# One-expert MoE stages: first expert copied behind the first look-up, each later look-up spread over three turns

## The chip, the cores and the metric

One core of one Trainium2 chip runs the whole program. The metric is the device time of one execution in microseconds (us); lower is better. Engine names are those of the profile: PE (matmul) with PEld (its weight load), DVE (vector), ACT (scalar), POOL (GpSimd, which issues the indirect DMAs) and SP (which issues the plain DMAs).

## The reference, cut to what matters

The program is six stages over 16 x 256 = 4096 tokens of 128 numbers, each adding to `x`: a routed MoE, a gated attention, the routed MoE again, a one-expert MoE, a retention, and the one-expert MoE again. The change touches only the one-expert MoE, which runs twice (the fourth and the sixth stage):

```python
def _L1_ffn_ref(x, router_w, router_b, w1, b1, w2, b2, game_emb):   # E = 8 experts, I = 512
    expert_idx = jnp.argmax(jnp.einsum('bsh,he->bse', x, router_w) + router_b, axis=-1)
    out = jnp.zeros_like(x)
    for e in range(n_experts):
        mask = (expert_idx == e)[..., None]
        sel = x + 0.1 * game_emb[e]
        h = jax.nn.gelu(jnp.einsum('bsh,hi->bsi', sel, w1[e]) + b1[e], approximate=False)
        y = jnp.einsum('bsi,ih->bsh', h, w2[e]) + b2[e]
        out = jnp.where(mask, y, out)
    return out
x = x + 0.5 * _L1_ffn_ref(_layernorm(x, axis=-1), ...)
```

## The kernel before, in words

A one-expert stage (`top1_moe`) sorts the tokens by expert into 39 tiles of 128 slots, each tile owned by one expert, and computes each tile with its owner's weights only. There is no scheduler: each engine runs its own list of instructions in the order in which it is written, and engines wait for each other on semaphores.

The head of the stage normalises `x` (DVE), stores it to DRAM (`normed`), computes router logits (PE), counts, and derives for each tile-of-tokens-and-expert its rank and position. Then come the **look-ups**. Look-up `k` finds, for the 384 slots of tiles 3k to 3k+2, which token sits there. It goes back and forth between two engines:

- DVE `reach(k)`: two comparisons of 128x384 (L1540), made one look-up ahead.
- PE, four matmuls of 384 columns into `found_bank` (L1700, L1701).
- DVE `late` (L1546), then `reach(k+1)`.
- PE, nine matmuls of one column into `index_bank` (L1707, L1709).
- DVE `source`, `spare`, `target` (L1553 to L1557), which are the indices of the gather and of the scatter; it signals `slots`.

Before the change three look-ups (`LOOKS_EARLY`) run one after the other ahead of the loop. After them DVE computes `begun` (L1563), PE sums it, and DVE copies the **owners** of the 39 tiles (L1566); it scales the expert embeddings (L1570) and fetches the first three tiles' experts. `fetch(n)` reads the owner of tile n into a register (L1576) and copies that expert's up-weights, biases and embedding, 128x645 numbers, into one of four `current` buffers (L1581).

The loop has 39 turns. In turn n:

- PE: transposes gathered tile n+3 (L1724), multiplies tile n+2 with the up-weights (`up`, L1730), multiplies tile n with the down-weights (L1744). When n is a multiple of 3, the PE's half of look-up 3 + n/3 follows in one piece.
- DVE: `fetch(n+3)`; when n is a multiple of 3 the whole DVE half of that look-up; then the bias addition that makes `y` of tile n (L1591).
- ACT: adds the embedding of tile n+3 (L1620), GELU of tile n+2 (L1627).
- POOL: gathers tile n+5 from `normed` (L1472, an indirect DMA), then, when `y` of tile n is there, scatters it to `token_out` (L1486). Six gathers are issued ahead of the loop, so gather n+5 stands in the list between scatter n-1 and scatter n, and the last gather (tile 38) just ahead of scatter 33.

After the loop SP loads the scattered rows back and DVE adds them to `x` (L1600).

Of the kernel before, what the change touches and what calls it, by code (L numbers as in the profile page):

```python
# [1358 lines left out]
def top1_moe(m, name, last):  # L1359

    nc, dram = m.nc, m.dram
    with stage(m, name, "top1_moe") as s:
# [66 lines left out]

        def beside(n):  # L1430

            look = LOOKS_EARLY + n // LOOK
            return (look,) if n % LOOK == 0 and look < LOOKS else ()

        with nc.Block() as block:
# [56 lines left out]
            def _(dve):  # L1492
# [49 lines left out]

                def look_up(k):

                    dve.wait_ge(found_summed, ONE + k + 1)
                    nc.vector.scalar_tensor_tensor(late[:, k % 2, :], found_bank, -float(LOOK * P * k), slot_number,  # L1546
                                                   ALU.add, ALU.is_lt).then_inc(late_ready, 1)
                    if k + 1 < LOOKS:
                        reach(k + 1)
                    dve.wait_ge(index_summed, ONE + k + 1)  # L1550
                    at = slice(LOOK * k, LOOK * k + LOOK)

                    nc.vector.tensor_scalar(source[:, at], index_bank, 1.0, None, ALU.mult)  # L1553
                    nc.vector.scalar_tensor_tensor(spare[:, k % 2, :], index_bank, float(TOKENS), m.c("slot_offset")[:, at],
                                                   ALU.is_ge, ALU.mult).then_inc(spare_ready, 1)
                    dve.wait_ge(spare_ready, ONE + k + 1)
                    nc.vector.tensor_tensor(target[:, at], index_bank, spare[:, k % 2, :], ALU.add).then_inc(slots, 1)  # L1557

                reach(0)
                for k in range(LOOKS_EARLY):  # L1560
                    look_up(k)
                for g in range(SETS1):
                    nc.vector.tensor_scalar(begun[:, g, :], m.c("count_ramp"), position[:, g:g + 1],  # L1563
                                            m.c("expert_first")[:, g:g + 1], ALU.is_ge, ALU.mult).then_inc(begun_ready, 1)
                dve.wait_ge(owner_summed, ONE + 1)
                nc.vector.tensor_scalar(owner[0:1, :], owner_bank, 1.0, None, ALU.mult).then_inc(owners_ready, 1)  # L1566
                dve.wait_ge(owners_ready, ONE + 1)

                dve.wait_ge(experts_loaded, ONE + 48)
                nc.vector.tensor_scalar(experts[:, :, EMB_AT], experts[:, :, EMB_AT], EMB_SCALE, None,  # L1570
                                        ALU.mult).then_inc(emb_scaled, 1)
                dve.wait_ge(emb_scaled, ONE + 1)

# [10 lines left out]
                def turn(n):  # L1584
                    if n + 3 < SLOT_TILES:
                        fetch(n + 3)
                    for k in beside(n):
                        look_up(k)
                    dve.wait_ge(y_free, ONE + 1 + n)
                    dve.wait_ge(y_summed, ONE + n + 1)  # L1590
                    nc.vector.tensor_tensor(y[:, n % RING, :], y_banks[n % 2], current[:, n % RING, B2_AT:W2_AT],  # L1591
                                            ALU.add).then_inc(y_ready, 1)

                for n in range(3):
                    fetch(n)
                for n in range(SLOT_TILES):
# [45 lines left out]
            def _(pe):  # L1642
# [51 lines left out]

                def look_up(k):

                    pe.wait_ge(reached_ready, ONE + SETS1 * (k + 1))
                    pe.wait_ge(slots, ONE + k)
                    for g in range(SETS1):
                        nc.tensor.matmul(found_bank, rank_steps[:, g, :], reached[:, k % 2, g, :], start=(g == 0), stop=False)  # L1700
                        last = nc.tensor.matmul(found_bank, pad_steps[:, g, :], reached[:, k % 2, g, :], start=False,  # L1701
                                                stop=(g == SETS1 - 1))
                    last.then_inc(found_summed, 1)
                    pe.wait_ge(late_ready, ONE + k + 1)
                    for u in range(LOOK):
# [5 lines left out]
                    last.then_inc(index_summed, 1)  # L1711

                pe.wait_ge(ranks_ready, ONE + 1)
                for k in range(LOOKS_EARLY):
                    look_up(k)
                pe.wait_ge(begun_ready, ONE + SETS1)
                for g in range(SETS1):
                    last = nc.tensor.matmul(owner_bank, m.ones_bf[:, 0:1], begun[:, g, :], start=(g == 0), stop=(g == SETS1 - 1))
                last.then_inc(owner_summed, 1)

                def transpose(n):

                    pe.wait_ge(gathered[n % XRING], 16 * (n // XRING) + 16)
                    nc.tensor.transpose(xst_banks[n % 2], xs[:, n % XRING, :], m.c("identity")).then_inc(xst_summed, 1)  # L1724
# [9 lines left out]
                def turn(n):  # L1734
# [12 lines left out]
                    last.then_inc(y_summed, 1)  # L1747
                    for k in beside(n):
                        look_up(k)

                for n in range(3):
                    if n == 2:
                        pe.wait_ge(xst_ready, ONE + 1)
                    transpose(n)
                pe.wait_ge(owners_ready, ONE + 1)
                pe.wait_ge(experts_loaded, ONE + 48)
                for n in range(2):
                    up(n)
                for n in range(SLOT_TILES):
# [210 lines left out]
```

## Time and profile before

| | us |
|---|---|
| median of 3 runs | 1209.06 |
| lowest and highest run | 1205.55, 1213.02 |
| profiled execution, its own time | 1210.65 |
| its span in the profile | 1208.9 |
| first look-up's `reach(0)` to first scatter, fourth stage | 824.39 to 846.44 |
| first scatter to scatter 33, fourth stage | 846.44 to 943.92 |
| first look-up's `reach(0)` to first scatter, sixth stage | 1060.05 to 1081.86 |
| first scatter to scatter 33, sixth stage | 1081.86 to 1178.30 |

Times inside the profile count from the start of the span. A row of the timeline gives start, duration, engine, line, operation, what is written and read, and in square brackets the idle time of the engine before it and what ended it. A row of the table of stretches gives, for each engine, busy microseconds and the number of instructions, then the clock granted to TensorE as a share of 2.4 GHz, and the DMA share.

### The profile page before, as it was taken

How to read it: one execution, taken by the hardware profiler on the slowest of the kernel's cores; microseconds unless marked ns; L12 is line 12 of the kernel's file. 1: busy time of each engine (PE TensorE's matmuls, PEld its weight loads, DVE VectorE, ACT ScalarE, POOL GpSimd, SP SyncE). 2: the span in 40 equal slices, each digit the busy share in tenths (PEclk: the TensorE clock that was granted, in tenths of full speed). 3: DMA queues.
4: the chain of work that ended last, by engine and by line, in shares of the span. 5: the costliest groups of instructions: out<-in, count | busy, mean ns of one | idle time of the engine just before them, and what ended most of it. 6: DMA issues, size and time to landing. Idle time of an engine off the chain costs nothing. (4 is left out here: it accounts for less than half of the span.)

```text
span 1208.9 us, 24383 instructions
## 1 busy us (share of the span) xinstructions
PE 809.3 (67%) x8708; PEld 639.4 (53%) x8708; DVE 568.1 (47%) x1809; ACT 351.6 (29%) x891; POOL 596.0 (49%) x586
## 2 busy tenths in 40 slices
PE   2556767606789999566567667155888469768882
PEld 2445656504456666455346455154776347647772
DVE  7643421246546666587343312364443356444432
ACT  2211211105923333323112211022444234224441
POOL 0378888840046767102788888401666300036671
PEclk9999976757879999685559967655999879569996
DMA  7943333370000000029533333752111300601125
GB/s 234 230 105 47 47 46 46 43 159 12 1 2 1 0 0 1 2 93 227 138 45 47 48 47 41 148 165 91 43 47 45 96 8 0 224 25 45 45 47 155
DMA packets 115842, 86.01 MB, mean 71 GB/s; under 512 B 17778, under 2 KB 106100, under 8 KB 115124
## 3 DMA queue, kind: packets, MB, share of 16 engines
q1 hardware_dynamic: 86196, 55.89, 16.6%
q0 software_dynamic: 29568, 29.12, 14.4%
q8 instruction: 43, 0.70, 0.3%
q14 instruction: 35, 0.29, 0.1%
HBM read 50.70 MB, written 34.28 MB: 70 GB/s over the span
## 5 line engine op out<-in xcount | busy, mean ns | idle before, releaser
L841 POOL DMA_INDIRECT sum<-s_y,s_index x128 | 204.8, 1600 | 39.0 <-issue 35.4
L1472 POOL DMA_INDIRECT s_xs<-normed,s_source x78 | 76.9, 986 | 187.8 <-DVE s_target L1557 164.7
L820 POOL DMA_INDIRECT s_got<-dispatch,s_index x128 | 127.0, 993 | 49.3 <-issue 35.6
L1486 POOL DMA_INDIRECT token_out<-s_y,s_target x78 | 77.0, 987 | 74.7 <-DVE s_y L1591 59.5
L572 DVE TENSOR_TENSOR s_y<-banks,s_weight 128x512 f32<-128x512 f32 x32 | 22.1, 691 | 150.9 <-POOLq L838 130.1
L1627 ACT ACTIVATE s_h_t<-banks,s_current 128x128 f32<-128x128 f32 x312 | 88.9, 372 | 7.9 <-PE banks L1730 7.6
L1744 PE MATMUL banks<-s_experts,s_h_t 128*128 x624 | 85.9, 280 | 2.9 <-DVE s_y L1591 2.7
L1730 PE MATMUL banks<-s_xs_t,s_current 128*128 128x128 f32 x624 | 87.3, 286 | 0.5 <-ACT s_xs_t L1620 0.5
L1730 PEld LDWEIGHTS banks<-s_xs_t,s_current 128*128 128x128 f32 x624 | 81.4, 203 | 5.0 <-ACT s_xs_t L1620 5.0
L1744 PEld LDWEIGHTS banks<-s_experts,s_h_t 128*128 128x128 f32 x624 | 75.7, 191 | 6.7 <-issue 4.7
L743 PE MATMUL banks<-s_gate_up,s_got_t 128*128 128x128 f32 x256 | 56.9, 392 | 22.0 <-ACT s_got_t L638 22.0
L752 PE MATMUL banks<-s_xn_t,s_shared_in 128*128 128x256 f32 x256 | 71.2, 428 | 0.0
L940 POOL TENSOR_TENSOR s_gates<-s_z,const 128x512 f32<-128x512 f32 x32 | 33.5, 1048 | 74.0 <-DVE s_z L1015 74.0
L1620 ACT ACTIVATE s_xs_t<-banks,s_current 128x128 f32<-128x128 f32 x78 | 28.7, 368 | 134.9 <-DVE s_current L1581 129.4
L743 PEld LDWEIGHTS banks<-s_gate_up,s_got_t 128*128 128x128 f32 x256 | 48.5, 283 | 32.8 <-ACT s_got_t L638 32.8
L1581 DVE TENSOR_SCALAR s_current<-s_experts 128x645 f32 x78 | 39.6, 508 | 45.3 <-DVE s_y L1591 17.0
L752 PEld LDWEIGHTS banks<-s_xn_t,s_shared_in 128*128 128x128 f32 x256 | 55.1, 227 | 7.9
L640 ACT ACTIVATE s_g_act<-s_g_min 128x256 f32<-128x256 f32 x32 | 13.3, 416 | 143.1 <-DVE s_g_min L555 143.1
L762 PE MATMUL banks<-s_shared_out,s_hidden 128*128 128x128 f32 x256 | 45.0, 333 | 13.2 <-DVE s_hidden L585 13.2
L294 DVE TENSOR_SCALAR s_xn<-x_all,s_ln_mean,s_ln_rstd 128x128 f32<-128x128 f32 (+1 forms) x192 | 50.7, 340 | 1.5 <-DMA s_router_b<-in_L_ffn_router_b 0.6
L762 PEld LDWEIGHTS banks<-s_shared_out,s_hidden 128*128 128x128 f32 x256 | 41.3, 244 | 16.7 <-DVE s_hidden L585 16.4
L1591 DVE TENSOR_TENSOR s_y<-banks,s_current 128x128 f32<-128x128 f32 x78 | 22.7, 291 | 51.0 <-PE banks L1744 51.0
(276 smaller groups left out, 1825.5 us busy)
## 6 DMA issues: line engine op xcount, KB each, us to landing
sum<-zeros SPq DMA_DIRECT2D x4, 2048.0 KB, 13.1
s_experts<-in_L_ffn_in SPq DMA_DIRECT2D x2, 2068.0 KB, 9.5
s_gate_up<-in_L_ffn_gate_up SPq DMA_DIRECT2D x2, 2048.0 KB, 8.7
dispatch<-s_xn SPq DMA_DIRECT2D x8, 512.0 KB, 8.6
s_down<-in_L_ffn_down SPq DMA_DIRECT2D x4, 1024.0 KB, 11.4
s_xn<-sum SPq DMA_DIRECT2D x8, 512.0 KB, 6.4
s_xn_t<-sum SPq DMA_DIRECT2D x8, 512.0 KB, 6.9
normed<-s_xn SPq DMA_DIRECT2D x8, 512.0 KB, 3.8
```

Of the source, the lines that this page charges most:

```text
L294: return self.nc.vector.tensor_scalar(out, self.m.x[:, tile, :], self.mean[:, at], self.rstd[:, at], ALU.subtract, ALU.mult)
L743: last = nc.tensor.matmul(gu_bank[:, k, :], got_t[:, P * k:P * k + P], gate_up[:, 2 * n + k // HALVES, :], start=True, stop=True)
L752: last = nc.tensor.matmul(bank[:, c, :], shared_in[:, at + P * c:at + P * c + P], xn_t[:, UNIT * P * k:UNIT * P * k + UNIT * P], start=Tru ...
L762: last = nc.tensor.matmul(shared_bank[:, H * u:H * u + H], hidden[:, c, P * u:P * u + P], shared_out[:, c, :], start=(c == 0), stop=(c == ...
L820: pool.indirect_dma_start(got[:, step % RING, n % GROUP, :], None, dispatch, bass.IndirectOffsetOnAxis(ap=index[:, n:n + 1], axis=0)).then ...
L841: pool.indirect_dma_start(sums[expert % 2], bass.IndirectOffsetOnAxis(ap=index[:, c:c + 1], axis=0), y[:, step % 2, c % GROUP, :], None, c ...
L1472: pool.indirect_dma_start(xs[:, n % XRING, :], None, normed, bass.IndirectOffsetOnAxis(ap=source[:, n:n + 1], axis=0)).then_inc(gathered[n ...
L1486: pool.indirect_dma_start(dram["token_out"], bass.IndirectOffsetOnAxis(ap=target[:, n:n + 1], axis=0), y[:, n % RING, :], None).then_inc(r ...
L1581: nc.vector.tensor_scalar(current[:, n % RING, :], experts[:, e, 0:W2_AT], 1.0, None, ALU.mult).then_inc(current_ready, 1)
L1627: last = nc.scalar.activation(h_t[:, n % RING, P * c:P * c + P], up_banks[n % UP_RING][:, P * c:P * c + P], ACT.Gelu, bias=current[:, n % ...
L1730: last = nc.tensor.matmul(up_banks[n % UP_RING][:, P * c:P * c + P], current[:, n % RING, P * c:P * c + P], xs_t[:, n % RING, :], start=Tr ...
L1744: last = nc.tensor.matmul(y_banks[n % 2], h_t[:, n % RING, P * c:P * c + P], experts[:, e, W2_AT + H * c:W2_AT + H * c + H], start=(c == 0 ...
```

## The change

Two things are reordered; no instruction is added or taken away.

1. Ahead of the loop, the owners are computed during the first look-up: `begun` and the owner sum stand beside `compare(0)`, the owner copy ahead of `place(0)`, the scaling and `fetch(0)` right behind it. `fetch(1)` and `fetch(2)` stand between the halves of looks 1 and 2. On PE the first transposes and `up(0)` stand between the parts of looks 1 and 2.
2. In the loop a look-up is cut in three. PE's `find` follows the down-matmuls of turn n = 0 mod 3. DVE's `compare` stands in turn 1 mod 3, ahead of `y`; PE's `add_up` follows that turn's down-matmuls. DVE's `place` stands in turn 2 mod 3, ahead of `y`.

```diff
-        def beside(n):
+        def beside(n, part):
             look = LOOKS_EARLY + n // LOOK
-            return (look,) if n % LOOK == 0 and look < LOOKS else ()
+            return (look,) if n % LOOK == part and look < LOOKS else ()
...
-                def look_up(k):
+                def compare(k):
                     dve.wait_ge(found_summed, ONE + k + 1)
                     nc.vector.scalar_tensor_tensor(late[:, k % 2, :], found_bank, -float(LOOK * P * k), slot_number,
                                                    ALU.add, ALU.is_lt).then_inc(late_ready, 1)
                     if k + 1 < LOOKS:
                         reach(k + 1)
+
+                def place(k):
+
                     dve.wait_ge(index_summed, ONE + k + 1)
...
-                    for k in beside(n):
-                        look_up(k)
+                    for k in beside(n, 1):
+                        compare(k)
+                    for k in beside(n, 2):
+                        place(k)
                     dve.wait_ge(y_free, ONE + 1 + n)
...
+                reach(0)
+                for g in range(SETS1):
+                    nc.vector.tensor_scalar(begun[:, g, :], m.c("count_ramp"), position[:, g:g + 1],
+                                            m.c("expert_first")[:, g:g + 1], ALU.is_ge, ALU.mult).then_inc(begun_ready, 1)
+                compare(0)
+                dve.wait_ge(owner_summed, ONE + 1)
+                nc.vector.tensor_scalar(owner[0:1, :], owner_bank, 1.0, None, ALU.mult).then_inc(owners_ready, 1)
+                place(0)
+                dve.wait_ge(experts_loaded, ONE + 48)
+                nc.vector.tensor_scalar(experts[:, :, EMB_AT], experts[:, :, EMB_AT], EMB_SCALE, None,
+                                        ALU.mult).then_inc(emb_scaled, 1)
+                dve.wait_ge(owners_ready, ONE + 1)
+                dve.wait_ge(emb_scaled, ONE + 1)
+                fetch(0)
+                compare(1)
+                fetch(1)
+                place(1)
+                fetch(2)
+                compare(2)
+                place(2)
                 for n in range(SLOT_TILES):
                     turn(n)
...
-                    for k in beside(n):
-                        look_up(k)
-
-                for n in range(3):
-                    if n == 2:
-                        pe.wait_ge(xst_ready, ONE + 1)
-                    transpose(n)
+                    for k in beside(n, 0):
+                        find(k)
+                    for k in beside(n, 1):
+                        add_up(k)
+
+                pe.wait_ge(ranks_ready, ONE + 1)
+                find(0)
+                pe.wait_ge(begun_ready, ONE + SETS1)
+                for g in range(SETS1):
+                    last = nc.tensor.matmul(owner_bank, m.ones_bf[:, 0:1], begun[:, g, :], start=(g == 0), stop=(g == SETS1 - 1))
+                last.then_inc(owner_summed, 1)
+                add_up(0)
+                find(1)
+                add_up(1)
+                transpose(0)
+                find(2)
+                transpose(1)
+                up(0)
+                add_up(2)
+                transpose(2)
                 pe.wait_ge(owners_ready, ONE + 1)
                 pe.wait_ge(experts_loaded, ONE + 48)
-                for n in range(2):
-                    up(n)
+                up(1)
```

`find(k)` is the old look-up's four matmuls with their two waits, `add_up(k)` its nine matmuls with the wait for `late`; `compare` and `place` are its two DVE halves.

## Rows read from the trace of the kernel before

**Rows 1.** Table of stretches: loops from scatter 0 to 33; their look-up-free ends.
```profile
846.44:943.92 97.48, 79.72 (x672) 68.78 (x672) 38.98 (x118) 47.17 (x165) 65.40 (x67) 1.00 0.17 45
1081.86:1178.30 96.44, 79.80 (x672) 68.69 (x672) 38.77 (x118) 47.08 (x165) 65.30 (x67) 1.00 0.17 46
927.92:943.92 16.00, 11.95 (x97) 10.89 (x96) 5.06 (x12) 8.66 (x30) 11.95 (x13) 1.00 0.23 47
1162.67:1178.30 15.63, 12.10 (x97) 10.90 (x96) 4.93 (x12) 8.69 (x30) 11.97 (x13) 1.00 0.23 47
```

**Rows 2.** Timeline, fourth stage, the look-up of turn 15.
```profile
888.43 0.10 PEld L1700 LDWEIGHTS banks<-s_reached,s_rank_steps 128*128 128x128 bf16 x1
...
889.40 0.56 DVE L1546 SCALAR_TENSOR_TENSOR s_late<-banks,const 128x384 bf16<-128x384 f32 x1 [1.93 <-PE banks L1701]
889.87 0.74 DVE L1540 TENSOR_SCALAR s_reached<-const,s_shifted 128x384 bf16<-128x384 f32 x2
...
890.86 0.29 DVE L1591 TENSOR_TENSOR s_y<-banks,s_current 128x128 f32<-128x128 f32 x1
891.43 0.97 POOL L1486 DMA_INDIRECT token_out<-s_y,s_target  x1 [1.71 <-DVE s_y L1591]
```

**Rows 3.** Timeline, fourth stage, looks 1 and 2 up to the first `y`.
```profile
829.88 0.56 DVE L1546 SCALAR_TENSOR_TENSOR s_late<-banks,const 128x384 bf16<-128x384 f32 x1 [1.62 <-PE banks L1701]
...
833.10 0.56 DVE L1546 SCALAR_TENSOR_TENSOR s_late<-banks,const 128x384 bf16<-128x384 f32 x1 [1.62 <-PE banks L1701]
...
835.55 0.18 DVE L1566 TENSOR_SCALAR s_owner<-banks 1x39 int32<-1x39 f32 x1 [0.32 <-PE banks L1718]
835.77 0.17 DVE L1570 TENSOR_SCALAR s_experts<-s_experts 128x8 f32<-128x8 f32 x1
837.00 0.50 DVE L1581 TENSOR_SCALAR s_current<-s_experts 128x645 f32 x1 [1.06 <-issue]
...
838.03 3.52 PEld L1730 LDWEIGHTS banks<-s_xs_t,s_current 128*128 128x128 f32 x16
...
842.66 1.06 PE L1744 MATMUL banks<-s_experts,s_h_t 128*128 x8
...
845.87 0.29 DVE L1591 TENSOR_TENSOR s_y<-banks,s_current 128x128 f32<-128x128 f32 x1
```

**Rows 4.** Table of stretches, the microsecond in which the granted clock rises.
```profile
841.00:842.00 1.00, 1.00 (x8) 1.00 (x8) 0.00 (x0) 0.47 (x3) 0.00 (x0) 0.67 0.00 0
```

**Rows 5.** The last expert load (L1447), fourth stage: its issue, and the line's time to landing.
```profile
808.49 3.83 SPq L1447 DMA_DIRECT2D s_experts<-in_L_ffn_w  x1
...
DMA to landing us min/median/max: 14.6/14.7/14.8
```

**Rows 6.** Timeline, sixth stage, turns 31 to 33, which have no look-up.
```profile
1171.70 0.97 POOL L1472 DMA_INDIRECT s_xs<-normed,s_source  x1 [0.30 <-issue]
1172.82 0.50 DVE L1581 TENSOR_SCALAR s_current<-s_experts 128x645 f32 x1 [0.57 <-DVE s_y L1591]
1172.97 1.20 POOL L1486 DMA_INDIRECT token_out<-s_y,s_target  x1 [0.30 <-issue]
...
1174.95 0.29 DVE L1591 TENSOR_TENSOR s_y<-banks,s_current 128x128 f32<-128x128 f32 x1 [1.63 <-PE banks L1744]
1175.28 0.33 PE L1724 MATMUL banks<-const,s_xs 128*128 128x128 f32 x1 [0.44 <-DMA s_xs<-normed,s_source]
...
1177.51 0.29 DVE L1591 TENSOR_TENSOR s_y<-banks,s_current 128x128 f32<-128x128 f32 x1 [1.19 <-PE banks L1744]
...
1178.30 0.98 POOL L1486 DMA_INDIRECT token_out<-s_y,s_target  x1 [0.30 <-issue]
```

**Rows 7.** Timeline, fourth stage, a `reach` and a gather at the same time.
```profile
830.36 0.79 DVE L1540 TENSOR_SCALAR s_reached<-const,s_shifted 128x384 bf16<-128x384 f32 x2
...
830.42 0.99 POOL L1472 DMA_INDIRECT s_xs<-normed,s_source  x1 [0.30 <-issue]
```

**Rows 8.** All 78 gathers (L1472), issue to landing: shortest, median, longest.
```profile
DMA to landing us min/median/max: 2.5/2.6/3.9
```

More of the change, by code:

```diff
@@ L1557, in look_up @@
                     nc.vector.tensor_tensor(target[:, at], index_bank, spare[:, k % 2, :], ALU.add).then_inc(slots, 1)
-                reach(0)
-                for k in range(LOOKS_EARLY):
-                    look_up(k)
[L1562 to L1572, printed above, removed]
                 def fetch(n):
@@ L1592, in turn @@
                                             ALU.add).then_inc(y_ready, 1)
-                for n in range(3):
-                    fetch(n)
+                reach(0)
[18 more added lines that the diff above has]
+                place(2)
                 for n in range(SLOT_TILES):
@@ L1693, in _, with find @@
                                  stop=True).then_inc(position_summed, 1)
-                def look_up(k):
+                def find(k):
                     pe.wait_ge(reached_ready, ONE + SETS1 * (k + 1))
@@ L1703, in look_up, with add_up @@
                     last.then_inc(found_summed, 1)
+                def add_up(k):
                     pe.wait_ge(late_ready, ONE + k + 1)
@@ L1711, in look_up @@
                     last.then_inc(index_summed, 1)
[L1713 to L1719, printed above, removed]
                 def transpose(n):
@@ L1747, in turn @@
                     last.then_inc(y_summed, 1)
-                    for k in beside(n):
-                        look_up(k)
-                for n in range(3):
-                    if n == 2:
-                        pe.wait_ge(xst_ready, ONE + 1)
-                    transpose(n)
+                    for k in beside(n, 0):
[17 more added lines that the diff above has]
+                transpose(2)
                 pe.wait_ge(owners_ready, ONE + 1)
                 pe.wait_ge(experts_loaded, ONE + 48)
-                for n in range(2):
-                    up(n)
+                up(1)
                 for n in range(SLOT_TILES):
```

## The prediction

> **What bounds the kernel now.** I first read the chain that ended last, to see which engine each stretch of the two one-expert stages hangs on, then the timeline of POOL alone, then all engines around one look-up. The chain runs in the loops from one POOL transfer to the next, broken once every third turn. A POOL transfer takes 0.98 us and the next follows 0.30 later; the stretch from scatter 0 to scatter 33 holds 67 of them, busy 65.4 us [rows 1]. Unbroken, its 66 steps would last 66 x (65.4/67 + 0.30) = 84.2 us. They last 97.48 and 96.44. So the loops are POOL's, plus 13.3 and 12.2 us in which POOL stands.
>
> Where it stands, one look-up tells [rows 2]. PE begins `find` at 888.43, DVE's `late` starts at 889.40, `reach` runs to 890.61, PE adds up, DVE places, and only then, at 890.86, comes the addition of `y`, although its matmuls ended before `find` began. The scatter starts 0.57 after that addition, having left POOL idle 1.71 us instead of 0.30. There are ten such turns in each loop. In the six turns behind the last look-up no such break exists: they take 16.00 and 15.63 us, 2.67 and 2.61 per turn [rows 1], against 2.95 and 2.92 over the whole stretches.
>
> The head is a different matter: POOL waits there for the first `y`. DVE's looks 1 and 2 come at 829.88 and 833.10, the owner copy only at 835.55, the first expert is copied at 837.00, PE starts the up-matmuls at 838.03, `y`'s matmuls at 842.66 last 1.06, and the addition then waits for look-up 3 until 845.87 [rows 3].
>
> **The change, part by part.** *Loop, the gain.* The look-up's DVE work no longer stands between a finished matmul and its `y` in one piece. What is late next? With the break gone it is POOL's own row, or the ring from a gather back to the scatter that stands five transfers behind it. The look-up-free turns show both [rows 6]: gather 36 is issued at 1171.70, its transposition starts at 1175.28 (3.58 later), `y` of turn 33 is added at 1177.51 (2.23 later), its scatter could start 0.57 after that, at 1178.08, and does start at 1178.30. So the ring is 6.38 us long, POOL's five steps are 6.4 to 6.6, and the spare is 0.22. The rate of these turns, 2.61 to 2.67, is therefore the rate to expect: 33 x 2.64 = 87.0 us, with 84.2 as the floor and 33 x 2.67 = 88.0 as the other rate.
>
> *Loop, what the three parts cost in their new places.* `find` falls behind the down-matmuls, where PE idled 0.44 waiting for the next gather [rows 6]; it takes under 0.97 (888.43 to 889.40, hand-over included) [rows 2], so the next transposition may start 0.2 to 0.5 late. `compare` falls behind `fetch`; it takes 889.40 to 890.61 = 1.21, and DVE idled 1.19 there before the addition at 1177.51: as good as hidden, with nothing to spare. Its wait for `find` is over by then, since `find` was queued a turn earlier; behind it stand only this turn's `y` and what follows from that. `add_up` and `place` are 0.3 to 0.5 each, in a PE gap and a DVE gap of the same sizes. The indices come two turns later than now, but gathers 3k to 3k+2 are issued from turn 3k-5 on and `place(k)` stands in turn 3k-7. Against the spare of 0.22 that leaves 0 to 0.3 us per look-up. I take 0.1, since the idle times match the work almost exactly: 1 us per loop, at most 3.
>
> So a loop should take 88.0 (84.2 to 91.0), and the two save 97.48 - 88.0 = 9.5 and 96.44 - 88.0 = 8.4, **17.9 us** (11.9 to 25.5).
>
> *Head.* Look-up 0 gains the two `begun` comparisons, hidden under `find(0)`, and the owner copy, 0.22 until the next instruction [rows 3], which is not hidden and delays the six early gathers as much; nothing needs them before the first transpositions, some microseconds later. Look-up 0's indices are ready one `find` ahead of look-up 1's `late` at 829.88: four passes of 384 columns at 1.2 GHz and the hand-overs, about 1.6 by my estimate, so near 828.3. The owner copy puts 0.2 ahead of them, the fetch follows the embedding scaling by 1.23 (835.77 to 837.00) and lasts 0.50. So `fetch(0)` ends near 830.2, look-up 1's `late` moves from 829.88 to about there, `fetch(1)` ahead of `place(1)` adds about a microsecond, and look-up 2's `late` comes at 834.35 instead of 833.10. From there PE's list is `up(0)`, `add_up(2)`, a transposition, `up(1)`, a transposition, `up(2)`, the down-matmuls: four groups of eight matmuls and some 1.2 us of small ones. Eight take 3.52/2 = 1.76 at the low clock and 1.06 at the high one [rows 3]. All at the low clock: 834.35 + 7.04 + 1.2 = 842.6, scatter at 843.3, 3.1 us earlier than 846.44. In the old head the granted clock, at 1.2 GHz till then, rose to 2.4 GHz at 841.33 (share 0.67 of that microsecond) [rows 4], 3.3 us after PE came back to steady work; PE is now back with `find(2)` near 832.9. If it rises as long after that, the scatter comes near 840.9, 5.5 us earlier. I take the middle, **4.3 us per stage, 8.6 in both**. Of it 2.1 are look-up 3 leaving the way of the first `y` (845.87 against 842.66 + 1.06 + 0.1), the rest is the earlier owner.
>
> `fetch(0)` now needs the experts at 828.5. The last of their loads was issued at 808.49 and lands 14.6 to 14.8 later, at 823.2 [rows 5], so 5 us of cover; each microsecond beyond would delay looks 1 and 2 and with them gathers 3 to 5, queued on DVE behind that wait. SP's list and the tail behind gather 38 are untouched.
>
> **Sum.** 1210.65, the profiled execution's time, less 17.9 and 8.6 is 1184.1. That execution lies 1.6 above the median of 1209.06, so I say 1183. With both parts at their bounds: 1210.65 - 25.5 - 11.0 = 1174 to 1210.65 - 11.9 - 6.2 = 1192.5.
>
> **A rule against it.** A `reach` that ran beside a gather took 0.79 for the pair instead of 0.74 [rows 2, 7], the gather 0.99 instead of 0.97; a scatter that started 0.15 behind a fetch took 1.20 [rows 6]. Before the change the loop's `reach` ran while POOL stood idle; now POOL never idles. By these rows nine pairs per loop cost about 0.1 each, which is in my 0 to 0.3. The Trainium skill, "SBUF — State Buffer", section "SBUF: two separate sides", says that VectorE in a two-port mode locks GpSimd out for the whole instruction, so that descriptors cannot be written. By it the nine pairs of 0.74 would stop POOL 6.7 us per loop; the 0.02 of rows 7 doesn't agree, the 0.2 of rows 6 does in part.
>
> **The rivals** (times on the profiled execution's scale).
>
> *The look-up still stands in the ring.* If `compare` and `find` delay `y` by the 1.0 us that a break costs now, the loops keep their time and only the heads gain: 1210.65 - 8.6 = 1202. For it: DVE's gap and `compare` are equal to 0.02. Against: PE no longer waits for DVE within a look-up. 12%.
>
> *POOL is stopped by DVE.* The nine `reach` pairs hold up POOL for all of their 0.74: 1184.1 + 2 x 6.7 = 1197.5. For it: the scatter of 1.20. Against: rows 7. 9%.
>
> *The early owner does nothing.* PE's new list puts `up(0)` ahead of `add_up(2)`, so the work ahead of the first `y` is only permuted, and the heads keep the 2.1 of look-up 3 alone: 1210.65 - 17.9 - 4.2 = 1188.5. For it: PE is busy from 838 on in any order. Against: it idles for much of 829 to 838. 12%.
>
> *Slower: the gathers land later the less POOL rests.* The longest landing is 3.9, the median 2.6 [rows 8], and in rows 6, with POOL unbroken, transposition follows issue by 3.58. The ring is that time plus 2.80 and holds 2.5 turns. The gain is gone when 33 turns take 97.48 + 4.3, 3.08 per turn, so at 7.7 us of ring, 4.9 of landing. At 5.2 a loop would take 105.6: 1210.65 - 8.6 + 8.1 + 9.2 = 1219. Against: the landing stayed at 3.58 over the last gathers. 5%.
>
> **How the numbers follow.** The forecast (1174 to 1192.5) has 62%, the early owner without effect 12%, the look-up in the ring 12%, POOL stopped 9%, slower 5%. The range must take in the first three cases near their times and most of the fourth: 1174 to 1199. A measurement of this kernel can't tell less than about 1% from no change; that bound is 1197. Faster by more: the first two cases and half of POOL stopped, 79%. Within 1%: 16%. Slower by more: 5%.
>
> **What would show it.** Right: POOL's scatters 0.30 behind the gathers in nearly every turn, 33 turns in about 88 us; no idle of `late` on PE in the loop; the first scatter 17 to 19 us after `reach(0)` instead of 22. Wrong: scatters that wait for `y` in turns 1 mod 3 (`compare` too long), POOL transfers much above 0.98 beside `reach`, or transpositions more than 4 us behind their gathers.

## The result and the profile after

The changed kernel takes 1176.3 us (median of four runs, 1173.86 to 1178.46); the kernel before, run on the same chip, 1210.0. The ratio is 0.9714 with a 95% interval of 0.9692 to 0.9735. The forecast was 1183, with 1174 to 1199 as its range. The profiled execution went from 1210.65 to 1175.21, 35.4 us less, where the sum had 26.5 less. It splits so, each part taken from POOL's rows: the two loops (scatter 0 to scatter 33) 21.8 us, forecast 17.9; the two heads (first gather to first scatter) 13.3 us, forecast 8.6; all else 0.3. Both terms were sized too small, the head's by more than half of itself.

The first view is the table of stretches over the two loops of the changed kernel, which answers to the first two lines of [rows 1] (busy time of PE, PEld, DVE, ACT and POOL, granted clock, DMA share, GB/s):

```profile
839.70:925.98 86.28, 76.16 (x690) 70.32 (x690) 40.76 (x124) 47.43 (x167) 66.05 (x66) 1.00 0.19 51
1056.88:1142.76 85.88, 76.01 (x688) 69.85 (x687) 41.25 (x124) 46.99 (x165) 65.76 (x67) 1.00 0.19 51
```

97.48 and 96.44 became 86.28 and 85.88 with the same work in them. 66 transfers of 0.97 with 0.30 behind each would last 83.8; of the rest, 2.0 and 1.7 us are transfers longer than 0.97, and only 0.4 and 0.3 are time in which POOL waited. Nothing but POOL's own row sets the loop now.

The second view is the timeline of one look-up in its three parts (start, duration, engine, line, operation), which answers to [rows 2]:

```profile
884.87 0.10 PEld L1709 LDWEIGHTS banks<-s_reached,s_rank_steps 128*128 128x128 bf16 x1
...
886.12 0.53 DVE L1570 TENSOR_SCALAR s_current<-s_experts 128x645 f32 x1 [0.57 <-DVE s_y L1582]
...
886.56 0.54 DVE L1547 SCALAR_TENSOR_TENSOR s_late<-banks,const 128x384 bf16<-128x384 f32 x1
...
887.02 0.76 DVE L1541 TENSOR_SCALAR s_reached<-const,s_shifted 128x384 bf16<-128x384 f32 x2
...
887.80 0.29 DVE L1582 TENSOR_TENSOR s_y<-banks,s_current 128x128 f32<-128x128 f32 x1
887.93 0.97 POOL L1473 DMA_INDIRECT s_xs<-normed,s_source  x1 [0.30 <-issue]
...
889.12 0.14 DVE L1557 TENSOR_SCALAR s_source<-banks 128x3 uint32<-128x3 f32 x1
...
889.20 0.98 POOL L1487 DMA_INDIRECT token_out<-s_y,s_target  x1 [0.30 <-issue]
```

`find` stands behind one turn's down-matmuls, `late` and `reach` fill DVE's gap in the next, `source` comes a turn later. The addition of `y` at 887.80 runs straight behind `reach`, with no idle time named ahead of it: the gap is full. Yet the scatter could start 0.57 later, at 888.37, and POOL takes it up at 889.20 in its own time. The spare of this `y` is 0.83 us; over the loops it is mostly 0.8 to 1.2 (median 0.9).

The third view is the timeline of the head, fourth stage, which answers to [rows 3], and the table of stretches for the microsecond in which the clock rises, which answers to [rows 4]:

```profile
828.03 0.18 DVE L1591 TENSOR_SCALAR s_owner<-banks 1x39 int32<-1x39 f32 x1
...
829.74 0.50 DVE L1570 TENSOR_SCALAR s_current<-s_experts 128x645 f32 x1 [1.12 <-issue]
830.16 0.56 DVE L1547 SCALAR_TENSOR_TENSOR s_late<-banks,const 128x384 bf16<-128x384 f32 x1
...
833.70 1.74 PEld L1734 LDWEIGHTS banks<-s_xs_t,s_current 128*128 128x128 f32 x8
...
833.94 0.56 DVE L1547 SCALAR_TENSOR_TENSOR s_late<-banks,const 128x384 bf16<-128x384 f32 x1 [0.55 <-PE banks L1710]
...
837.94 1.08 PE L1748 MATMUL banks<-s_experts,s_h_t 128*128 x8
...
839.13 0.29 DVE L1582 TENSOR_TENSOR s_y<-banks,s_current 128x128 f32<-128x128 f32 x1 [1.76 <-PE banks L1748]
...
839.70 0.99 POOL L1487 DMA_INDIRECT token_out<-s_y,s_target  x1 [2.81 <-DVE s_y L1582]
```

```profile
835.00:836.00 1.00, 0.96 (x14) 0.86 (x14) 0.28 (x3) 0.00 (x0) 0.70 (x2) 0.85 0.13 33
```

The up-matmuls of tile 0 start at 833.70 instead of 838.03, a little ahead of the third `late`; the addition follows `y`'s matmuls by 0.1 instead of waiting for look-up 3; and a share of 0.85 puts the rise of the clock from 1.2 to 2.4 GHz at 835.3. In the kernel before, the share of 0.67 puts it at 841.7.

### The profile page after: what moved, and what is told of

The parts are those of the page before. It is cut to its first block and busy times, and to the rows that moved or that the text cites. A ratio compares the mean times of both kernels' runs of the same rounds, so it can differ in the third digit from the quotient of the medians.

```text
span 1173.4 us, 24381 instructions
## 1 busy us (share of the span) xinstructions
PE 794.3 (68%) x8708; PEld 636.3 (54%) x8708; DVE 569.5 (49%) x1809; ACT 350.6 (30%) x891; POOL 598.1 (51%) x586
## 3 DMA queue, kind: packets, MB, share of 16 engines
q1 hardware_dynamic: 86196, 55.89, 17.2%
## 5 line engine op out<-in xcount | busy, mean ns | idle before, releaser
L1734 PE MATMUL banks<-s_xs_t,s_current 128*128 128x128 f32 x624 | 84.3, 279 | 0.0
L1570 DVE TENSOR_SCALAR s_current<-s_experts 128x645 f32 x78 | 42.1, 539 | 46.2 <-ACT s_h_t L1636 20.9
L640 ACT ACTIVATE s_g_act<-s_g_min 128x256 f32<-128x256 f32 x32 | 13.3, 416 | 143.9 <-DVE s_g_min L555 143.9
L762 PEld LDWEIGHTS banks<-s_shared_out,s_hidden 128*128 128x128 f32 x256 | 41.8, 247 | 17.2 <-DVE s_hidden L585 16.9
```

The costliest lines, as they stand in the source:

```text
L762: last = nc.tensor.matmul(shared_bank[:, H * u:H * u + H], hidden[:, c, P * u:P * u + P], shared_out[:, c, :], start=(c == 0), stop=(c == ...
L1570: nc.vector.tensor_scalar(current[:, n % RING, :], experts[:, e, 0:W2_AT], 1.0, None, ALU.mult).then_inc(current_ready, 1)
L1734: last = nc.tensor.matmul(up_banks[n % UP_RING][:, P * c:P * c + P], current[:, n % RING, P * c:P * c + P], xs_t[:, n % RING, :], start=Tr ...
```

## The experiments

The theory from the two traces: the loop is POOL's row alone, since a full tile's gather lands in 2.6 us and leaves `y` a spare of 0.9; the head gained more because the order of the work is worth more than I had it, and the clock rose earlier. The main rival is the prediction's own ring, 6.38 us long with a spare of 0.22. Each ratio is to the kernel before, run beside it, with its 95% interval.

**The two halves apart: head_only and loop_only.** The first has the new head and the old look-ups in one piece, the second the reverse. The edit of head_only to the changed kernel, on DVE (PE's is alike; loop_only has the head's two lists of before, with its own parts of a look-up):

```diff
-                    for k in beside(n, 1):
-                        compare(k)
-                    for k in beside(n, 2):
-                        place(k)
+                    for k in beside(n, 0):
+                        compare(k)
+                        place(k)
```

> The new head (owners during look-up 0), but each later look-up in one piece as before, look-up 3 in front of the first y. Prediction's terms: the early owner is worth 4.3 - 2.1 = 2.2 us per stage, so -4.4 us, ratio to before 0.996, with loops still at 97.5 and 96.4 us. My theory after the result: the early owner is worth 6.6 - 2.1 = 4.5 per stage (the clock also rises some 6 us earlier), so -9 us, ratio 0.992, first gather to first scatter 12.6 us instead of 17.2. Rival (the early owner only permutes PE's list): no change, ratio 1.000, 17.2 us.

Measured: 1200.97 us, 0.994 (0.9918 to 0.9962). Loops 96.64 and 96.03; first gather to first scatter 12.79 and 12.66, against 17.34 and 17.11 before: 4.5 per stage. The early owner, with the earlier rise of the clock that comes with it (7.1 and 7.3 us behind the first gather instead of 12.6 and 12.4), is worth twice what the prediction gave it.

> The old head, the look-ups of the loop in three parts. Prediction's terms: 17.9 us from the loops and 2.1 per stage from look-up 3 that leaves the way of the first y, -22 us, ratio 0.982, loops of 88.0 us. My theory after the result (nothing but POOL's own row sets the loop): loops of 86.0 us, -21.8 and -4.2, together -26, ratio 0.9785; first gather to first scatter 15.1 us. Rival (the loop is faster only because the new head fills it differently): loops above 90 us and a ratio above 0.985.

Measured: 1185.62 us, 0.9818 (0.9791 to 0.9844). Its two loops in the table of stretches, and the microsecond at whose end its clock rises in the fourth stage:

```profile
844.72:931.07 86.35, 75.52 (x688) 69.67 (x688) 40.65 (x124) 47.14 (x165) 66.23 (x67) 1.00 0.18 51
1066.44:1152.54 86.10, 76.33 (x690) 70.31 (x690) 41.34 (x124) 46.77 (x165) 65.97 (x66) 1.00 0.18 51
```

```profile
842.00:843.00 1.00, 1.00 (x7) 1.00 (x7) 0.00 (x0) 0.71 (x3) 0.00 (x0) 0.51 0.00 0
```

The loops have their whole gain without the new head. The head gained only 1.1 per stage instead of 2.1: its order up to the up-matmuls is that of before, but the clock rose 1.9 us later (842.98, which is 5.3 behind the first up-matmul, against 3.4 in the kernel before). So the clock has to be tried by itself. The spans nearly add up: 25.8 less here and 10.5 less in head_only, 36.3 together, against 35.5 for the whole change. The medians add up less well: 22.3 and 7.0, 29.3 together, against 33.7, with intervals of some 3 us on each ratio. That loop_only's time meets the prediction's terms (0.982) is partly luck, as its loops gained more than forecast and its heads less.

**How long is the spare: two_part.** Compare and place stand in one turn, so that DVE waits for PE's nine small matmuls ahead of `y`.

```diff
                     for k in beside(n, 1):
                         compare(k)
-                    for k in beside(n, 2):
                         place(k)
```

> The changed kernel with the placing of each look-up put right behind its comparing, in turn 1 of 3: DVE waits there for PE's nine small matmuls and y comes about 0.9 us later in that turn. Prediction's ring (spare of 0.22 us between a y and its scatter): about 0.7 us lost in each of 20 look-ups, +14 us on the changed kernel, ratio to before 0.983. My theory (full tiles land in 2.6 us, so y is ready 0.8 to 1.2 us ahead of its turn on POOL): 0 to 0.2 us per look-up, 0 to +4 us, ratio 0.971 to 0.975.

Measured: 1179.37 us, 0.9747 (0.9719 to 0.9774).

```profile
842.13:929.21 87.08, 76.98 (x689) 69.97 (x689) 40.28 (x124) 47.53 (x167) 66.23 (x66) 1.00 0.18 51
1059.55:1148.77 89.22, 78.77 (x692) 72.11 (x691) 40.64 (x124) 47.08 (x165) 67.18 (x66) 0.98 0.18 49
```

One look-up turn, with the end of its wait for PE's small matmuls, its `y` and its scatter:

```profile
898.70 0.16 DVE L1557 TENSOR_SCALAR s_source<-banks 128x3 uint32<-128x3 f32 x1 [0.39 <-PE banks L1720]
...
899.04 0.29 DVE L1581 TENSOR_TENSOR s_y<-banks,s_current 128x128 f32<-128x128 f32 x1
...
900.15 1.12 POOL L1487 DMA_INDIRECT token_out<-s_y,s_target  x1 [0.30 <-issue]
```

The loops took 0.8 and 3.3 us more than in the changed kernel, a little over the top of my 0 to 4. The time alone doesn't refute the ring. In the look-up turns `y` came some 0.6 us behind its matmuls instead of 0.1 to 0.2, so about 0.5 later and not the 0.9 on which the ring's 14 us rest; with a spare of 0.22 that is about 0.3 a look-up, 5 to 6 us. The rows refute it: `y` was still 0.5 us ahead of its scatter (median of the look-up turns; 0.54 in the one shown), where a spare of 0.22 would have made POOL wait in all 20. It waited in three of them, 1.0 us in all. Of the rest of the loss, some 1.7 us are waits in the sixth stage in and behind a stretch at 1.2 GHz (1138.4 to 1141.8), where no look-up stands any more, and some 1.6 us are longer transfers.

**Why the last gathers land late: pads_spread and pads_late.** The empty slots of a tile all read the same row of zeros; tiles 35 to 38 hold almost nothing else (five tokens in all over the two stages, by the reference's routing). In pads_spread each empty slot reads a row among the tokens' instead; by the factor of -0.8, five neighbouring slots share four rows.

```diff
-                    nc.vector.tensor_scalar(source[:, at], index_bank, 1.0, None, ALU.mult)
...
                     dve.wait_ge(spare_ready, ONE + k + 1)
+                    nc.vector.scalar_tensor_tensor(source[:, at], spare[:, k % 2, :], -0.8, index_bank, ALU.mult, ALU.add)
```

> The changed kernel, but an empty slot gathers a row of its own among the tokens' rows instead of the one row of zeros that all empty slots share; what it computes from that goes to a spare row as before, so the result is the same, and DVE has as many instructions. My theory (many empty slots read one row, and that makes a gather land late): tiles 35 to 38, which hold empty slots only, land in 2.6 to 2.9 us instead of 3.5 to 4.2, the stretch from scatter 33 to 38 is about 1.2 us shorter per stage, -2 to -3 us on the changed kernel, ratio to before 0.969. Rival (landings are late at the end because POOL has not rested for so long, the prediction's fourth rival in small): landings of tiles 35 to 38 stay at 3.5 to 4.2 and the ratio at 0.971.

Measured: 1175.08 us, 0.9711 (0.9683 to 0.9738). The gather of tile 38 and its transposition, first in the changed kernel, then in pads_spread:

```profile
924.71 0.97 POOL L1473 DMA_INDIRECT s_xs<-normed,s_source  x1 [0.30 <-issue]
...
928.88 0.33 PE L1728 MATMUL banks<-const,s_xs 128*128 128x128 f32 x1 [1.11 <-DMA s_xs<-normed,s_source]
```

```profile
926.52 0.97 POOL L1473 DMA_INDIRECT s_xs<-normed,s_source  x1 [0.30 <-issue]
...
929.01 0.33 PE L1727 MATMUL banks<-const,s_xs 128*128 128x128 f32 x1 [0.24 <-DMA s_xs<-normed,s_source]
```

4.17 became 2.49. Of the eight such gathers six follow suit (2.5 to 2.7), one came at 2.95 and one stayed at 3.65. The last is tile 35 of the fourth stage, which took 3.3 to 3.7 in the three later kernels with spread rows too; why stays open. POOL is as unbroken as before, so late landing comes in the main with the rows read, not with POOL's lack of rest. From scatter 33 to 38 it takes 9.43 and 9.63 instead of 11.18 and 10.54. The time is the same all the same: heads and loops were each 0.3 to 0.7 longer.

> As pads_spread, but for the look-ups of the loop only; the three look-ups of the head keep the shared row of zeros and the old order of their three small DVE operations. My theory (in pads_spread the tail gained 1.75 and 0.9 us, and the head lost it again because source now waits for spare in each of the head's look-ups): heads as in the changed kernel, tails of 9.5 us, -2.5 us on it, ratio to it 0.998. Rival (the head of pads_spread was longer only because the clock rose late by chance): nothing that differs from pads_spread.

Measured: 1172.77 us, 0.971 (0.9681 to 0.9738), beside 0.9702 for the changed kernel on the same chip: no difference to be told. Heads of 10.09 and 11.08 (in pads_spread the clock rose 1.7 and 0.5 us later, which goes for most of its longer heads), tails of 9.62 and 9.82, but loops of 86.78 and 87.18. That the gain is given back in the loop neither theory had; fetch_plain below shows by what.

**The clock in the head: after_again and warm_looks.**

> The changed kernel itself, run beside the other three kernels of this set. Ratio to before 0.969 to 0.974. Loops of 86.0 to 86.5 us. If the rise of the clock comes at a varying delay behind PE's return to steady work, first gather to first scatter differs from the 10.3 and 10.8 us of the first profile by up to 1 us; if the head is set by the order of the instructions alone, it is the same within 0.1.

> The changed kernel with matmuls that nobody reads on PE in the gaps between routing and the first transposition (12 ahead of the counts, 4, 2, 3, 2 and 3 in the gaps of look-ups 0 and 1, 128x256 each, 0.21 us at the low clock). My theory (the head's missing microseconds are a matter of when the clock rises): the clock is at 2.4 GHz by the time of look-up 0, the four passes of each find take 0.64 us instead of 1.28 and up(0) 0.97 instead of 1.74, so the first scatter comes about 2.5 us earlier per stage, -5 us, ratio to the changed kernel 0.996. Rival (the head is set by DVE's chain and its hand-overs, the clock hides behind it): less than 1 us per stage. Against both, if the added matmuls stand in the way: the head gets longer.

`warm(n)` is n such matmuls into a bank that is written anew before it is read; twelve more stand ahead of the counts.

```diff
+                warm(4)
                 pe.wait_ge(ranks_ready, ONE + 1)
                 find(0)
...
+                warm(2)
                 add_up(0)
+                warm(3)
                 find(1)
+                warm(2)
                 add_up(1)
+                warm(3)
                 transpose(0)
```

after_again: 1173.7 us, 0.9702 (0.9679 to 0.9725). warm_looks: 1171.16 us, 0.9692 (0.967 to 0.9714). In us behind the first gather of the stage, fourth and sixth stage, with the rise of the clock worked out from half-microsecond stretches:

```
                  first up-matmul   clock rises     first scatter
before              9.12   8.81     12.56  12.43    17.34  17.11
loop_only           9.13   8.82     14.47  14.44    16.20  16.03
head_only           4.53   4.49      7.11   7.26    12.79  12.66
changed kernel      4.53   4.50      5.91   7.70    10.32  10.83
after_again         4.53   4.49      7.63   8.45    10.92  11.19
returned_direct     4.53   4.63      7.45   8.67    10.66  11.29
pads_late           4.53   4.49      5.57   8.23    10.09  11.08
warm_looks          4.23   4.49     -0.18   5.42     9.69   9.85
```

Up to the first up-matmul every execution of one order keeps the same times within 0.15 us. From there the first scatter follows the rise of the clock, which comes 1.0 to 4.0 us behind it with the new head: each microsecond of that costs some 0.4, (11.29 - 10.09) / (8.67 - 5.57). These are one or two profiles of each kernel, so the slope is a reading, not a test. In warm_looks the clock rose ahead of the first gather in the fourth stage; in the sixth it had risen at -8.23, but fell at -4.82 and rose again only at 5.42, so that the look-ups ran at 1.2 GHz there. The heads take 9.7 and 9.9, 1.0 less than the changed kernel's mean of 10.8 over its two profiles. That is at the bound of the rival (less than 1 us per stage), far from my 2.5. The fourth stage shows why: with the clock high, the third `late` came 0.85 us earlier and followed DVE's copy without a wait for PE (0.55 in the changed kernel), while the second, which stood behind DVE's own work before, came no earlier. From there DVE's chain sets the look-ups. As times the two kernels can't be told apart.

**What the 0.30 between transfers is not: returned_direct.** DVE waits for old scatters itself, POOL has two operations less per turn.

```diff
-                    if n >= RING - 1:
-                        before = n - RING + 1
-                        pool.wait_ge(returned[before % RING], 16 * (before // RING) + 16)
-                        pool.sem_inc(y_free, 1)
...
-                    dve.wait_ge(y_free, ONE + 1 + n)
+                    if n >= RING:
+                        dve.wait_ge(returned[n % RING], 16 * (n // RING))
```

> The changed kernel, but POOL no longer waits for an old scatter to return and no longer passes that on to DVE: DVE waits for the scatter itself ahead of y. Per turn POOL has one wait and one semaphore operation less. My theory (the 0.30 us between two POOL transfers is the same behind a gather, where these stand, as behind a scatter, where they don't): gap and loops unchanged, 86 us, ratio to the changed kernel 1.000. Rival (they are part of the gap): 0.05 to 0.1 us less in each of 33 turns, loops 1.7 to 3.3 us shorter, ratio 0.995 to 0.997.

Measured: 1174.95 us, 0.972 (0.9699 to 0.9741), loops 86.28 and 86.50. The gap isn't made of these.

**What makes transfers long: fetch_plain.**

```diff
-                    nc.vector.tensor_scalar(current[:, n % RING, :], experts[:, e, 0:W2_AT], 1.0, None,
-                                            ALU.mult).then_inc(current_ready, 1)
+                    nc.vector.tensor_tensor(current[:, n % RING, :], experts[:, e, 0:W2_AT], m.zeros[:, 0:W2_AT],
+                                            ALU.add).then_inc(current_ready, 1)
```

> The changed kernel, but the copy of each tile's expert (128x645) is made by adding a tile of zeros, an operation with two inputs, instead of multiplying by one; its values are the same. In the changed kernel the loop's 66 POOL transfers last 65.8 to 66.3 us, 1.7 to 2.3 more than 66 x 0.97, and the long ones lie beside such a copy. My theory (the one-input copy of 0.50 us holds POOL up, as the Trainium skill, SBUF — State Buffer, section SBUF: two separate sides, has it for VectorE's two-port mode): transfers at 0.97 us nearly throughout, loops of 84.2 to 84.8 us, -3 to -4 us in all, ratio to the changed kernel 0.997, although the copy itself takes about 0.73 us. Rival (the long transfers have to do with the DMAs' own traffic): transfers as before, loops 86 us or longer.

Measured: 1181.21 us, 0.9762 (0.9735 to 0.9789), slower than the changed kernel; loops 89.05 and 88.24. But the rows show two different things. A copy that starts half a microsecond into a transfer, first in the changed kernel (one input), then in fetch_plain (two); the second pair of either is a copy that is running when a transfer starts, and the third of the changed kernel a copy that starts later in one:

```profile
893.20 1.10 POOL L1473 DMA_INDIRECT s_xs<-normed,s_source  x1 [0.30 <-issue]
893.69 0.50 DVE L1570 TENSOR_SCALAR s_current<-s_experts 128x645 f32 x1 [0.57 <-ACT s_h_t L1636]
...
844.77 0.50 DVE L1570 TENSOR_SCALAR s_current<-s_experts 128x645 f32 x1 [0.64 <-ACT s_h_t L1636]
845.00 1.12 POOL L1487 DMA_INDIRECT token_out<-s_y,s_target  x1 [0.30 <-issue]
...
906.43 0.97 POOL L1473 DMA_INDIRECT s_xs<-normed,s_source  x1 [0.30 <-issue]
907.08 0.63 DVE L1570 TENSOR_SCALAR s_current<-s_experts 128x645 f32 x1 [0.57 <-ACT s_h_t L1636]
```

```profile
891.90 0.97 POOL L1473 DMA_INDIRECT s_xs<-normed,s_source  x1 [0.31 <-PE banks L1728]
892.37 0.83 DVE L1570 TENSOR_TENSOR s_current<-s_experts,zeros 128x645 f32<-128x645 f32 x1 [0.58 <-ACT s_h_t L1636]
...
884.41 0.83 DVE L1570 TENSOR_TENSOR s_current<-s_experts,zeros 128x645 f32<-128x645 f32 x1 [0.92 <-DVE s_y L1582]
884.84 1.25 POOL L1487 DMA_INDIRECT token_out<-s_y,s_target  x1 [0.30 <-issue]
```

Over both loops of the changed kernel, 18 transfers see a copy start 0.3 to 0.6 into them; they last 1.04 on average, 10 of them over 1.0. In fetch_plain there are 26 such, at 0.97, and none over 1.0: the copy with one input does hold transfers up, in their middle. A copy that still runs when a transfer starts holds up its beginning, whichever of the two it is: in fetch_plain 17 transfers that start with 0.3 us or more of it still to run last 1.34 on average, up to 1.62, and in the changed kernel ten that start with 0.2 to 0.35 of the shorter copy to run last 1.05 to 1.18.

The ends agree within some 0.02 us. A transfer held up at its beginning ends 0.85 after the copy's end in both kernels, one held up in its middle 0.12 after it, and a one-input copy that starts 0.6 to 0.7 into a transfer is itself stretched, from 0.50 us to between 0.56 and 0.68, so that it ends 1.27 after the transfer's start. The two-input copy is never stretched. So copy and transfer wait for each other, at two points of the transfer.

My theory held for the cause and fell for the time. The 62 transfers of the changed kernel with no copy beside them last 0.98; the three of them over 1.0 (1.02, 1.14 and 1.16) lie beside a `reach`. The Trainium skill, "SBUF — State Buffer", section "Who interferes with whom", has both: a VectorE operation in a two-port mode shuts GpSimd out altogether, one with two SBUF inputs only keeps it from reading SBUF. The runs agree with both, if the one-input copy runs in such a mode, reading the indices is the transfer's beginning and writing descriptors its middle; these three conditions no run shows.

It also explains pads_late: there 45 transfers, not 18, had a copy start 0.3 to 0.6 into them, 3.4 us of lengthening in all instead of 1.3. The place varies from run to run too (27 and 1.9 us in after_again), but the other kernels with spread rows have 43 to 47. That their earlier landings moved the copies there is the likely reason, not a tested one.

**Towards a faster kernel: pads_warm, warm_routing, warm_all.** PE works through the routing ahead of the head at 1.2 GHz, with 1.00 of its time busy, for 20 us. warm_routing puts unread matmuls into it, pads_warm is pads_late and warm_looks in one:

```diff
+                warm(16)
                 pe.wait_ge(small_loaded, ONE + SMALL)
...
                     transposed(i)
                     if i:
+                        warm(2)
                         routed(i - 1)
```

> The changed kernel with matmuls that nobody reads on PE ahead of the routing (16 of 128x256) and two between the transpositions and the logits of each group in it. In both kernels PE works through the routing's 20 us (798.4 to 818.6 in the fourth stage) at a granted clock of 0.50. My theory (the clock can rise there too, and the routing hangs on PE): groups of 1.7 us instead of 2.45, 4 to 6 us per stage, -8 to -12 us, ratio to the changed kernel 0.991. Rival (the clock stays low or falls again within the routing): 8 groups x 0.43 us more, +3.4 us per stage, ratio 1.006.

> pads_late and warm_looks together on the changed kernel: a row of its own for each empty slot of the loop's look-ups, and unread matmuls in the gaps of the head. If the gains are independent (tails about 1 us shorter, first scatter about 1 us earlier, per stage): -3 to -4 us on the changed kernel, ratio to before 0.968. If the longer transfers that the pads kernels showed in the loop (0.3 to 1.3 us per loop) come with the spread rows, half of it is lost again: ratio 0.969 to 0.970.

pads_warm: 1170.98 us, 0.9686 (0.9659 to 0.9712): heads of 9.63 and 9.44, tails of 9.79 and 9.77, loops of 86.69 and 86.73. The gains in heads and tails add up, 0.4 and 0.9 us go back in the loops, and the whole can't be told from warm_looks. warm_routing: 1173.89 us, 0.9711 (0.9686 to 0.9737), no change, and the reason stands in two rows of its table of stretches, the routing in the fourth and in the sixth stage:

```profile
802.00:804.00 2.00, 2.00 (x21) 1.96 (x21) 2.00 (x9) 0.60 (x1) 0.00 (x0) 1.00 0.92 258
...
1016.00:1018.00 2.00, 2.00 (x12) 1.88 (x11) 2.00 (x9) 0.60 (x1) 0.00 (x0) 0.50 0.91 257
```

21 matmuls in 2 us against 12. In the fourth stage the clock rose and the first gather came 7.2 us earlier after the stage's start, of which 4.0 were lost again, since the first expert's copy now waited for its load. In the sixth the clock was high as the 16 matmuls began; they were done 1.6 us before the routing could start, from 1014 on the clock was low for the rest of it, and the stage took 2.5 us longer to its first gather. Both of my cases came true, one in each stage. So warm_all has 28 of them, and loads the experts ahead of the stores:

> pads_warm and warm_routing together on the changed kernel, with 28 unread matmuls ahead of the routing instead of 16 (in the sixth stage of warm_routing they ended 1.6 us before the routing began and the clock fell), 16 behind it instead of 12, and the three expert loads issued ahead of the stores of the normalised tokens (in the fourth stage of warm_routing the first copy of an expert had to wait for them). If the clock is high through the routing in both stages: first gather some 7 us earlier per stage, with first scatter another 1 us earlier and tails 1 us shorter: -16 to -18 us on the changed kernel, ratio to before 0.957. If it holds in one stage only: -6 us or less on the changed kernel, ratio 0.966 or more. If the clock rises in neither: ratio 0.975, slower than the changed kernel.

Measured: 1157.29 us (1156.83 to 1160.37), **0.9576 (0.956 to 0.9591)**. The routing in both stages:

```profile
800.00:802.00 2.00, 2.00 (x22) 1.95 (x20) 2.00 (x9) 0.78 (x2) 0.00 (x0) 1.00 1.01 357
...
1010.00:1012.00 2.00, 2.00 (x21) 1.95 (x20) 2.00 (x9) 0.60 (x1) 0.00 (x0) 1.00 1.03 316
```

From the stage's start to its first scatter it takes 37.95 and 37.23 instead of 44.75 and 45.23. This kernel is faster than the one before and, by 1.4%, than the changed one (0.9576 / 0.9714). Its heads, first gather to first scatter, are 10.0 and 10.1 us: the clock was low again in their look-ups. What the order of the loads is worth by itself was not tried.

## Why the prediction was right or wrong

*What bounds the loop, and the step that frees it:* right. One count was off: look-up 3 stands ahead of scatter 0, so POOL stood at nine look-ups in each loop (scatters 3 to 27) and not at ten. The loop alone gave 86.35 and 86.10. The term was sized at 88.0: the rate of 2.64 should have been 2.61, and the 0.1 per look-up was nothing.

*The ring with a spare of 0.22:* wrong. It was read from gather 36 [rows 6], whose slots are all empty and which lands a microsecond later than a full tile's; the median of 2.6 stood in [rows 8]. The turns I took as a sample of the loop without look-ups were the loop's least typical ones. Read from the changed kernel's own rows the spare is 0.9 (median), and in two_part, with `y` half a microsecond later, POOL waited in three look-up turns of 20. The rival "gathers land later the less POOL rests" rested on the same rows; spreading the rows put the landing back to 2.5 to 2.7 in six of eight gathers with POOL just as busy.

*The head, 4.3 us per stage:* the term that was mis-sized. Measured: 7.0 and 6.3, and 6.4 and 5.9 in the second profile; from `reach(0)` to the first scatter it took 15.1 and 15.6, where I had looked for 17 to 19. I put four groups of matmuls behind the third `late`, expected at 834.35. In fact `up(0)` started ahead of it, at 833.70, and the order of the work alone is worth 4.6 and 4.3 (first up-matmul) and about 2.1 (look-up 3). Then I took the middle of an end with the clock low throughout and one with a rise 3.3 us after PE's return; the rise came in that time or sooner in some heads (835.3 for a forecast 836.2), later in others, but in each of them ahead of the first `y`. The upper end, 5.5, was too low too. It also rested on a misread row: a share of 0.67 of that microsecond puts the old rise at 841.7 and not at 841.33, so 3.6 us after PE's return; read rightly, the term would have been smaller still.

*Early owner without effect:* is refuted by head_only, 4.5 us per stage.

*The look-up still in the ring:* is refuted by the loops' 86.

*POOL stopped by DVE:* the price of 6.7 per loop is refuted, but not the rule behind it. The expert's copy holds POOL up far more often than `reach`, which did so in three transfers without a copy beside them, some 0.4 us over both loops. In all it is little: the transfers of a loop together are 1.3 to 1.4 us over 66 x 0.97 in the kernel before, 1.7 to 2.0 in the changed one.

*The signs of being wrong:* two of the three did show, in small. Those few transfers beside `reach` are one; the other is the last tile's transposition, 4.17 behind its gather in the fourth stage, an empty tile that came behind scatter 33 and kept nothing waiting in the loop.

*Loads of the experts with 5 us of cover:* right; warm_routing, which moved the head ahead by more than that, had to wait for them.

## What to carry to other kernels

Before the end of a loop is taken as a sample of its steady state, see whether its data are typical; here the last tiles were empty and their gathers slow. Once a loop is one engine's unbroken row, look at what lengthens the operations on that row: a copy's place relative to a transfer cost here most of what spreading the gathers had won. And look at the granted clock of a stretch together with its busy share: 20 us of busy PE at 1.2 GHz hid as much as the change brought to a head.

## What the runs showed of the hardware

- Of a gather whose 128 descriptors (or nearly all) read one row, the transposition followed the issue by 3.6 to 4.2 us in the changed kernel, of one spread over some 100 rows by 2.5 to 2.7 in six cases of eight, with the same 0.97 us on POOL.
- A copy on VectorE (one input, 0.50 us) that still ran 0.2 us or more into a POOL transfer made it end 0.85 us after the copy, one that started 0.4 to 0.5 into it 0.12 after the copy; one that started 0.6 to 0.7 into it was stretched itself. With two inputs only the first of these showed.
- PE was 1.00 busy for 20 us of routing (transpositions of 128 columns and matmuls of 8) with the granted clock at 0.50 throughout; with two 256-column matmuls per group and 28 ahead of it the clock was at 2.4 GHz through it (share 0.98 in the fourth stage, 1.00 in the sixth), and from the stage's start to the routing's end it took 17.2 and 16.4 us instead of 23.6.
- With the same order of instructions in the head the clock rose between 1.0 and 4.0 us after the first up-matmul, over the executions and the two stages, and the first scatter came up to 1.2 us apart.
